# A new order of all engines in a cross-attention step, and result rows by ScalarE and GpSimd

## The edit

Every engine's order within a step is new. TensorE starts with scores(b, 0). The statistics are transposed into ps_m in place of ps_b, ahead of the last two projections of q, and the first copy of the extra rows is apart from the broadcast to the others. Where VectorE added ps_a or ps_b and x_keep into y, ScalarE now copies the bank to y and GpSimd adds x_keep in place, at the end of its step. SyncE's program is the same: `store(off(b, -2), t)` and `load_residual(b)` wait on `s_yr`, which GpSimd now counts up.

```diff
 # TensorE
@@ x_transpose
-                            pe.wait_ge(s_yr, at(b, NT, -3 * NT))
+                            pe.wait_ge(s_ye, at(b, NT, -3 * NT))
@@ max_scores
+                            wait(pe, s_ex, b, 2, -1)
@@ stats_transpose
-                            last = nc.tensor.transpose(ps_b[:, t * P:(t + 1) * P], stats[:, t, :], ident[:])
+                            last = nc.tensor.transpose(ps_m[:, 0, t * P:(t + 1) * P], stats[:, t, :], ident[:])
@@ step
+                        if Bs:
+                            scores(b, 0)
+                        if Cs:
+                            sum_heads(c, 0)
                         if A:
                             max_scores(a, 0)
+                        if Ds:
+                            attn_transpose(d, A)
+                        if Bs:
+                            scores(b, 1)
                         if Cs:
-                            sum_heads(c, 0)
-                        if Bs:
-                            scores(b, 0)
-                        if Ds:
-                            attn_transpose(d, A, Bs)
-                        if Bs:
-                            scores(b, 1)
+                            sum_heads(c, 1)
                         if A:
                             max_scores(a, 1)
-                        if Cs:
-                            sum_heads(c, 1)
                         if Ds:
                             project_out(d, 0)
...
                         if Bs:
                             scores(b, 4)
+                            scores(b, 5)
+                        if Cs:
+                            sum_heads(c, 2)
                         if A:
                             max_scores(a, 4)
-                        if Cs:
-                            sum_heads(c, 2)
-                        if Bs:
-                            scores(b, 5)
                         if E:
                             project(e, 0)
-                            project(e, 1)
+                        if Bs:
+                            scores(b, 6)
                         if Cs:
                             sum_heads(c, 3)
-                        if Bs:
-                            scores(b, 6)
+                        if A:
+                            stats_transpose(a)
                         if E:
+                            project(e, 1)
                             project(e, 2)
-                        if A:
-                            stats_transpose(a, E, Ds)
 # ScalarE
+                        def y_out(t):
+                            act.wait_ge(s_op, at(d, NT, t + 1))
+                            if t == 0 and (n is None or n >= 4):
+                                act.wait_ge(s_y[par(d)], nth(d, 32, -32))
+                            nc.scalar.copy(y[par(d)][:, t, :], (ps_a, ps_b)[t][:, 0:D]).then_inc(s_ye, 1)
@@ step: before  exps(0) a_hi exps(1) exps(2) exps(3) x_hi exps(4) exps(5) q_hi(0) q_hi(1) exps(6) q_hi(2) extra
@@ step: after   a_hi exps(0) exps(1) y_out(0) exps(2) y_out(1) exps(3) x_hi exps(4) exps(5) q_hi(0) exps(6) extra q_hi(1) q_hi(2) extra_quads
 # VectorE
-                        def finish(t):
-                            dve.wait_ge(s_op, at(d, NT, t + 1))
...
-                            nc.vector.tensor_tensor(y[par(d)][:, t, :], (ps_a, ps_b)[t][:, 0:D], x_keep[par(d)][:, t, :],
-                                                    ALU.add).then_inc(s_yr, 1)
@@ step: before  maxima(0) spread_values(0..2) a_lo maxima(1) norm(0) finish(0) maxima(2) finish(1) maxima(3) x_lo maxima(4) image_maxima q_lo(0) q_lo(1) norm(1) q_lo(2)
@@ step: after   spread_values(0) maxima(0) a_lo maxima(1) spread_values(1) maxima(2) spread_values(2) norm(0) maxima(3) x_lo maxima(4) image_maxima q_lo(0) norm(1) q_lo(1) q_lo(2)
 # GpSimd
+                        def finish(t):
+                            pool.wait_ge(s_ye, at(d, NT, t + 1))
+                            if t == 0:
+                                pool.wait_ge(s_xb, at(d, 1, 1))
+                            nc.gpsimd.tensor_tensor(y[par(d)][:, t, :], y[par(d)][:, t, :], x_keep[par(d)][:, t, :],
+                                                    ALU.add).then_inc(s_yr, 1)
@@ step: before  rest(0) rest(1) add_heads(0) rest(2) add_bias rest(3) rest(4) rest(5) rest(6) place_mask add_heads(1)
@@ step: after   rest(0) rest(1) add_bias rest(2) rest(3) rest(4) add_heads(0) rest(5) add_heads(1) place_mask rest(6) finish(0) finish(1)
```

More of the change, by code:

```diff
@@ L567, in xattn_kernel @@
             s_yr = sem("y_ready")
+            s_ye = sem("y_evacuated")
             s_xk = [sem(f"residual_loaded{q}") for q in range(2)]
@@ L810, in x_transpose @@
                         if n is None or n >= 2:
-                            pe.wait_ge(s_yr, at(b, NT, -3 * NT))
+                            pe.wait_ge(s_ye, at(b, NT, -3 * NT))
                         else:
                             wait(pe, s_qlo, b, QUADS, 0)
-                            wait(pe, s_ex, b, 2, -2)
                         for t in range(NT):
@@ L855, in max_scores, with stats_transpose @@
                         last.then_inc(s_mps, 1)
-                    def stats_transpose(b, E, Ds):
+                    def stats_transpose(b):
                         pe.wait_ge(s_ip, at(b, 1, 1))
[L860 to L863, removed]
                         for t in range(NT):
-                            last = nc.tensor.transpose(ps_b[:, t * P:(t + 1) * P], stats[:, t, :], ident[:])
+                            last = nc.tensor.transpose(ps_m[:, 0, t * P:(t + 1) * P], stats[:, t, :], ident[:])
                         last.then_inc(s_et, 1)
@@ L910, in sum_heads, with attn_transpose @@
                         last.then_inc(s_pv, 1)
-                    def attn_transpose(b, A, Bs):
-                        if Bs:
-                            pe.wait_ge(s_ex, at(b, 2, 5))
+                    def attn_transpose(b, A):
                         if A:
@@ L918, in attn_transpose @@
                         else:
-                            wait(pe, s_yr, b, NT, 0)
+                            wait(pe, s_ye, b, NT, 0)
                         for t in range(NT):
@@ L1054, in a_hi, with extra_quads @@
                             nc.scalar.activation(aT2[0:64, :], ps_b[0:64, 0:S], ACT.Copy, scale=f[0:64]).then_inc(s_ahi, 1)
+                        def y_out(t):
[3 more added lines that the diff above has]
+                            nc.scalar.copy(y[par(d)][:, t, :], (ps_a, ps_b)[t][:, 0:D]).then_inc(s_ye, 1)
                         def extra():
                             act.wait_ge(s_et, at(a, 1, 1))
-                            nc.scalar.copy(q_ex[par(a)][QD:P, 0, :], ps_b[QD:P, 0:S]).then_inc(s_ex, 1)
+                            nc.scalar.copy(q_ex[par(a)][QD:P, 0, :], ps_m[QD:P, 0, 0:S]).then_inc(s_ex, 1)
+                        def extra_quads():
                             act.wait_ge(s_ex, at(a, 2, 1))
@@ L1074, in step @@
                                 tail_hi(1, u)
-                        if Bs:
-                            exps(0)
                         if Ds:
@@ L1079, in step @@
                         if Bs:
+                            exps(0)
                             exps(1)
+                        if Ds:
+                            y_out(0)
+                        if Bs:
                             exps(2)
+                        if Ds:
+                            y_out(1)
+                        if Bs:
                             exps(3)
@@ L1089, in step @@
                             q_hi(0)
-                            q_hi(1)
                         if Bs:
                             exps(6)
+                        if A:
+                            extra()
                         if E:
+                            q_hi(1)
                             q_hi(2)
                         if A:
-                            extra()
+                            extra_quads()
                     sched(act, step)
@@ L1339, in spread_values @@
                                 own_rows[:].rearrange("p t (n c) -> p t n c", n=SLOTS)[:, t], ALU.mult).then_inc(s_vx, 1)
+                        if Bs:
+                            spread_values(0)
                         if A:
                             maxima(0)
[L1343 to L1346, removed]
                         if Ds:
@@ L1350, in step @@
                             maxima(1)
+                        if Bs:
+                            spread_values(1)
+                        if A:
+                            maxima(2)
+                        if Bs:
+                            spread_values(2)
                         if Cs:
                             norm(0)
-                        if Ds:
[L1354 to L1358, removed]
                         if A:
@@ L1367, in step @@
                             q_lo(0)
-                            q_lo(1)
                         if Cs:
@@ L1371, in step @@
```

(25 more changed lines are left out.)

## What the kernel has to compute

```python
q = _split_heads(hidden_states @ w_q, HEADS)
out_text = _merge_heads(_sdpa(q, _split_heads(text @ w_k, HEADS), _split_heads(text @ w_v, HEADS)))
out_ip = _merge_heads(_sdpa(q, _split_heads(ip_h @ w_k_ip, HEADS), _split_heads(ip_h @ w_v_ip, HEADS), mask=mask_ip))
out = out_text + IP_SCALE * out_ip
out = out @ w_out + b_out
out = out + residual
```

## Baseline

| | |
|---|---|
| time, median of 3 runs | 1300.56 us (1299.95 to 1302.89) |
| the profiled execution: its time, its span | 1301.75 us, 1300.0 us |
| busy share of the span: TensorE, VectorE, ScalarE, GpSimd | 91%, 80%, 66%, 59% |
| the same from 800 to 900 us | 94.9, 84.7, 75.1, 71.8 of 100 us |
| granted clock of TensorE from 280 to 1200 us | 1.00 |
| SyncE: issue of one store of y | 0.47 us |
| GpSimd: copy of the mask | 0.20 us |
| VectorE: addition of the residual, one of two tiles | 0.48 us |

### Its profile

How to read it: one execution, slowest core, us unless ns; L and a number is a source line. 1 busy time by engine, 2 the same in 40 slices (tenths; PEclk the granted TensorE clock), 3 DMA queues, 4 the chain that set the end, 5 groups by cost and what they waited for, 6 DMA issues and landing times.

```text
span 1300.0 us, 34051 instructions
## 1 busy us (share of the span) xinstructions
PE 1179.9 (91%) x12734; PEld 1120.3 (86%) x12734; DVE 1040.8 (80%) x2182; ACT 857.4 (66%) x1795; POOL 760.8 (59%) x876
## 2 busy tenths in 40 slices
PE   6999878489999999999999999999999999999986
PEld 5898878379999998999999999999999999999885
DVE  5688865568888888888888888888888888888883
ACT  2343433467777777777777777777777777777772
POOL 0111110057777777777777777777777777777774
PEclk9999988789999999999999999999999999999998
DMA  6388887655455444454554444444545454555431
GB/s 168 66 190 176 155 155 145 109 108 119 111 114 114 111 111 113 110 118 113 114 111 111 111 111 111 111 111 111 116 115 116 115 116 114 116 111 113 101 73 41
DMA packets 361459, 151.30 MB, mean 116 GB/s; under 512 B 298641, under 2 KB 350865, under 8 KB 360017
## 3 DMA queue, kind: packets, MB, share of 16 engines
q1 hardware_dynamic: 361296, 149.13, 52.0%
HBM read 88.17 MB, written 39.90 MB: 99 GB/s over the span
## 4 chain that ended last, share of the span: by engine, by line
PE 56%; DVE 19%; ACT 9%; issue 6%; SPq 3%; POOL 2%; DMA 1%; DVEq 0%; POOLq 0%
PE ps_a L832 12%; PE ps_b L832 10%; PE ps_s L877 7%; PE ps_o L907 7%; PE ps_s L883 6%; PE ps_m L853 5%; DVE q_hi_lo L1271 4%; DVE heads L1303 4%; DVE aT_lo L1311 4%; ACT aT_hi L1053 3%; ACT prob L1068 3%; PE ps_v L199 3%; PE ps_a L818 2%; PE ps_k L199 2%; DVE inv L1299 2%
## 5 line engine op out<-in xcount | busy, mean ns | idle before, releaser
L1399 POOL TENSOR_TENSOR prob_lo<-prob,prob_hi 128x512 f16<-128x512 f32 (+1 forms) x448 | 486.6, 1099 | 228.5 <-ACT prob_hi L1069 228.3
L1068 ACT ACTIVATE prob<-ps_s 128x512 f32<-128x512 f32 (+1 forms) x448 | 253.3, 565 | 224.4 <-PE ps_s L883 223.9
L877 PE MATMUL ps_s<-q_hi_lo,keys 128*128 128x256 f32 x960 | 262.4, 310 | 6.2 <-DMA q_hi_extra<-q_hi_lo 6.1
L1069 ACT ACTIVATE prob_hi<-ps_s 128x512 f16<-128x512 f32 (+1 forms) x448 | 250.7, 560 | 0.0
L883 PE MATMUL ps_s<-q_hi_extra,keys 128*128 128x256 f32 x960 | 235.5, 282 | 0.0
L1289 DVE TENSOR_REDUCE stats<-ps_m 128x8 f32<-128x552 f32 x320 | 231.0, 722 | 0.0
L907 PE MATMUL ps_o<-values,prob_hi 128*128 128x68 f16 (+7 forms) x3584 | 199.5, 192 | 27.1 <-DVE heads L1303 27.1
L907 PEld LDWEIGHTS ps_o<-values,prob_hi 128*128 128x128 f16 x3584 | 175.3, 98 | 55.5 <-issue 41.1
L907 PE MATMUL ps_o<-values,prob_lo 128*128 128x68 f16 (+3 forms) x1792 | 190.3, 192 | 0.0
L877 PEld LDWEIGHTS ps_s<-q_hi_lo,keys 128*128 128x128 f32 x960 | 172.7, 190 | 6.6 <-DMA q_hi_extra<-q_hi_lo 6.5
L883 PEld LDWEIGHTS ps_s<-q_hi_extra,keys 128*128 128x128 f32 x960 | 173.7, 190 | 0.1
(11 more groups left out here) (179 smaller groups left out, 2916.6 us busy)
## 6 DMA issues: line engine op xcount, KB each, us to landing
x_in<-in_x_dram SPq DMA_DIRECT2D x64, 320.0 KB, 2.9
q_hi_extra<-q_hi_lo SPq DMA_DIRECT2D x64, 320.0 KB, 3.3
x_keep<-in_x_dram SPq DMA_DIRECT2D x64, 320.0 KB, 4.2
out_dram<-y SPq DMA_DIRECT2D x128, 160.0 KB, 2.9
k_scratch<-k_stage SPq DMA_DIRECT2D x16, 770.0 KB, 5.7
keys<-k_scratch SPq DMA_DIRECT2D x256, 48.1 KB, 2.1
ctx_in<-in_ctx_dram SPq DMA_DIRECT2D x64, 128.0 KB, 2.8
keys<-k_scratch SPq DMA_DIRECT2D x256, 24.1 KB, 1.9
```

Source lines behind the costliest of these rows:

```text
L877: mm(ps, keys[:, n, 0, quad, c:c + P], q_hl[n][:, quad, :], start=i == 0, stop=False)
L1068: nc.scalar.activation(prob[:, s, 0:w], ps_s[(b[1] + s) % 2][:, 0:w], ACT.Exp)
L1069: nc.scalar.activation(prob_hi[par(b)][:, s, 0:w], ps_s[(b[1] + s) % 2][:, 0:w], ACT.Exp).then_inc(s_hi, 1)
L1399: nc.gpsimd.tensor_tensor(prob_lo[par(b)][:, s, 0:w], prob[:, s, 0:w], prob_hi[par(b)][:, s, 0:w], ALU.subtract).then_inc(s_lo, 1)
```

## A guess before measuring

TensorE bounds the steady part; without its two waits a step takes 15.2 us, but GpSimd's residual loop holds it at 15.6. Saving 0.38 us times 62 takes 24 us off 1300.56: 1277 us, between 1255 and 1304.

## Measured

The kernel now needs 2.7% less time.

The kernel after took 1264.29 us (median of 4 runs, 1263.03 to 1269.94), the kernel before 1300.46 us in the same runs: a ratio of 0.9727, 95% interval 0.9694 to 0.9759. The forecast was 1277 us, between 1255 and 1304.

A forecast was written before the change was run, and what follows sets the result against it.

The forecast's parts named there:

- That alone would give 15.2 us a step: TensorE's step, 15.98 us, without its waits for aT_lo and the normed heads, 0.78 us a step: about 1252 us.
- This closes a loop of one step: GpSimd's residual additions, SyncE's store, x_keep's load, then GpSimd's next bias addition through to its additions: 15.6 to 15.8 us.
- the way to a slower kernel: Residual load lands later than 4.2 us or delays SyncE's key loads and q copy: 16.3 us a step, 1320 us; slower 0.15.

## Looking back

### Why the prediction was right in its outcome and wrong in its steps

**The cause of the gain.** The kernel fell from 1300.5 to 1264.3 us because TensorE, busy for 95% of the steady part before (875 of 920 us) and so what sets the step, no longer waits for aT_lo (22.8 us) and for the normed heads (24.9 us). The prediction named both. Its step fell from 15.98 to 15.4 us, which over some 62 steps is the 36 us. With ScalarE's high part put first, and nothing else changed, the kernel before took 1275.8 us, and the first wait was gone: that alone is 25 us. For the second wait, the earlier norm alone made the kernel before slower, 1350.0 us, since the transposed statistics then had to wait for ps_b (66.6 us in 57 steps); only in the new order, with the statistics in ps_m, is the wait gone at no such cost. This combination wasn't run by itself on the kernel before, so its own share isn't shown. The recorded waits are not the whole account either: a new wait of 28.6 us came, and TensorE's busy time in a step fell too, from 15.2 to 14.9 us (busy time from 280 to 1200 us by the number of steps), with the same products. The prediction also said that the norm moves ahead of four operations on q's low part; it moves ahead of two.

**The result rows.** The prediction treated the move of the rows to ScalarE and GpSimd as a cost only. In the two placements tried, keeping them on VectorE was worse: with the rows added by VectorE the new order took 1313.3 us, and 1309.5 us with the additions placed earlier, both slower than the kernel before, because the transposes of x then waited for VectorE (76.0 and 68.6 us) to empty the banks. ScalarE's two copies, 0.43 us each, empty them in time. This gain the prediction did not see. That VectorE can't do it in any placement isn't shown: in the second one 1.12 of the 1.16 us that TensorE waited a step were a VectorE multiplication held by GpSimd's bias addition (1.56 us against 0.44).

**"That alone would give 15.2 us a step".** Too high. The prediction took the step of 15.98 less the recorded waits of 0.78. With the copy of q issued earlier and the bias addition left out, TensorE's step in the new order was 14.7 us, 14.6 of them busy. A wait cost more than its record: the products behind it took 1.44 us against 1.33 without it, and the sum of heads 0.80 against 0.65. Those two terms are 0.26 us of the missing 0.5; the rest is not assigned.

**"This closes a loop of one step", 15.6 to 15.8 us.** The prediction's loop goes from GpSimd's additions of the residual over SyncE's store and the next load of x_keep to the bias addition in GpSimd's next step, and back to the additions. It exists, but its size was off, and it isn't what mostly held the kernel after. The terms as listed add up to 15.7 to 15.9, not 15.6 to 15.8. The mis-sized term is the landing of x_keep, a median of 3.2 us and not 4.2 (the reason given, no loads of x_in right ahead of it, fits but was not isolated). With the copy of q moved out of the way, one turn with a landing of 3.5 us took 15.0 us, which is the sum with that term put right, and the median turn took 14.8, hardly above TensorE's own 14.7. In the kernel after GpSimd waited for x_keep in only 28 of some 61 steps, 12.7 us.

**What gave part of the gain back.** This is the step that failed: the prediction gave the loop as what holds the new step, and had the late copy of q only as the way to a slower kernel. GpSimd's two additions at the end of its step release SyncE's stores, and behind them the residual, six loads of values and eight of keys are issued ahead of the copy of q, 9.2 us in one queue; then the copy takes 3.4 us, and TensorE, which now begins a step with the scores that need it, waited 28.6 us in 33 steps. With the copy issued ahead of the keys, and nothing else changed, the kernel took 1240.1 us, 24 us less. With the bias addition left out instead, 1.6 us less work for GpSimd a step, it took 1261.7 us, 2.6 less, which is within the noise; with both, 1222.4 us. So the queue's order was the first limit. The second came with GpSimd's bias addition, in part through its loop and in part through VectorE: with the early copy alone, five of 60 steps were 1.6 to 1.7 us longer because a multiplication of VectorE was held for 2.8 to 2.9 us beside GpSimd's work, 8.3 of the 14.8 us by which the 60 steps exceed 14.7 each. Some late copies have another reason: 17 times, 7.3 us in all, SyncE waited for ScalarE's high part of q before it issued the copy.

**Why 1277 came near 1264.** In part by luck, as two errors offset each other: TensorE's own step was 0.5 us lower than reckoned, and the hold on top of it, ascribed to the wrong chain, was 0.7 us (15.4 less 14.7) where 0.4 (15.6 less 15.2) had been assumed. The time lay in the range, but the sum was not confirmed term by term.

**A caution from two runs.** Moving SyncE's stores behind all its loads also ended the wait for the copy of q, and yet took 1273.3 us: the copy was then issued 0.5 us behind the load of x_keep, whose landing rose from 3.2 to 3.8 us, and GpSimd's loop ruled, with 89.9 us of waiting for that load in 62 steps. That the two transfers slowed each other fits, but was not isolated. Moving the bias later on top of that took 1278.6 us, as it filled the stretch of GpSimd's step that had no slack. Neither run says what limits the kernel after.

### What to carry to other kernels

When an operation moves to another engine, follow its semaphore to every queue that waits on it in order: here one wait of SyncE for the result rows held every transfer issued behind them, and the last of these fed the bottleneck. List the loops of one step (engine, store, load, engine) with their lengths, and expect the next one right behind the one removed. Count a removed wait of TensorE with what the restart costs, and look at a shared bank's other users before moving an operation on one engine alone.

### What the runs showed of the hardware

VectorE's multiplication of two operands in SBUF was held until a GpSimd instruction that had begun earlier was done: 1.56 us where 401 ns was the mean before. In the kernel after the same cost appears on its larger form: the 128x800 multiplications took a mean of 966 ns against 567 before, with GpSimd busy for 89% of the steady part against 72%. In the kernel after it was not what mostly held TensorE. With the copy of q issued earlier, it was: five times, one multiplication of 128x800 took 2.8 to 2.9 us, and in the one shown it ended only after three kinds of GpSimd work in a row, the mask copy that had begun before it and a remainder and two additions that began 0.01 and 0.65 us after it.

Issuing transfers was a cost of its own. SyncE spent about 0.45 us on each of fourteen small loads; from the first store to the copy of q it took 9.2 us, against 3.4 us for the copy itself. The Trainium skill, "DMA: Bandwidth & Descriptors", section "Issuing engines are not separate DMA queues", calls the sequencer's time to start a transfer usually small beside the transfer. For one load of keys here it was about 0.45 us beside a landing of 1.9 to 2.1 us; it was the sum of issues in one queue, and not one of them, that held the copy back.
